# Packing the 78-row last chunk of a CIN layer's products: two matmuls of 117 rows in place of three of 78

**Profile.** The page is one execution under the profiler, slowest core; times in us unless marked ns, Lnnn a source line. Parts: engine busy times, 40 slices in busy tenths (PEclk is TensorE's granted clock), DMA queues, the critical chain, the costliest instruction groups (busy, mean ns, idle before and its releaser), DMA issues.

```text
span 1344.3 us, 22813 instructions
## 1 busy us (share of the span) xinstructions
PE 1275.9 (95%) x6420; PEld 1040.5 (77%) x6420; DVE 1004.8 (75%) x2952; ACT 944.5 (70%) x3093; POOL 953.8 (71%) x988
## 2 busy tenths in 40 slices
PE   4279999999999999999999999999999999999997
PEld 3158888888878878888888878888887888888776
DVE  2059888867897788967888588966899578867870
ACT  2047888757886778867886688867788578866881
POOL 7776888847896778866898578967798245544462
PEclk9679999999999999999999999999999999999998
DMA  6045546653665356635566446644466435653441
GB/s 231 12 106 128 119 105 145 137 113 60 141 146 119 78 107 150 145 81 105 113 141 131 98 81 136 146 103 86 104 151 137 104 74 131 144 125 76 92 83 35
DMA packets 68498, 151.85 MB, mean 113 GB/s; under 512 B 18386, under 2 KB 23770, under 8 KB 68116
## 3 DMA queue, kind: packets, MB, share of 16 engines
q0 software_dynamic: 28416, 86.47, 34.9%
q1 hardware_dynamic: 39956, 63.93, 16.6%
HBM read 10.22 MB, written 0.00 MB: 8 GB/s over the span
## 4 chain that ended last, share of the span: by engine, by line
PE 88%; ACT 4%; POOL 3%; DMA 1%; issue 1%; SPq 1%; DVE 0%; POOLq 0%
PE part L683 22%; PE part L687 21%; PE part L684 20%; PE ps_top L706 5%; PE ps_x L666 4%; PE ps_x L663 4%; PE ps_x L664 4%; PE ps_misc L697 3%; POOL gathered L289 3%; ACT terms L453 2%; PE ps_top L718 2%; ACT pair_sums L435 1%; PE ps_top L727 1%; PE ps_misc L651 1%; PE ps_misc L644 1%
## 5 line engine op out<-in xcount | busy, mean ns | idle before, releaser
L453 ACT ACTIVATE terms<-part,x_t 128x128 f32<-128x128 f32 x2560 | 701.9, 407 | 276.0 <-PE part L687 275.7
L588 DVE SCALAR_TENSOR_TENSOR terms<-part,x_t,terms 128x128 f32<-128x128 f32 x2304 | 643.7, 343 | 150.8 <-PE part L687 140.6
L683 PE MATMUL part<-w_hi,x_hi 128*128 128x512 f32 (+1 forms) x1280 | 512.2, 400 | 0.1
L687 PE MATMUL part<-w_hi,x_lo 128*128 128x512 f32 (+1 forms) x1280 | 498.2, 389 | 0.0
L684 PE MATMUL part<-w_lo,x_hi 128*128 128x512 f32 (+1 forms) x1280 | 497.7, 389 | 0.0
L289 POOL DMA_INDIRECT gathered<-in_tbl,ids x312 | 353.7, 1134 | 71.8 <-issue 54.5
L683 PEld LDWEIGHTS part<-w_hi,x_hi 128*128 128x128 f32 x1280 | 241.0, 188 | 59.9 <-DVE terms L588 11.0
L687 PEld LDWEIGHTS part<-w_hi,x_lo 128*128 128x128 f32 x1280 | 240.7, 188 | 51.3 <-DVE x_lo L565 0.3
L684 PEld LDWEIGHTS part<-w_lo,x_hi 128*128 128x128 f32 x1280 | 241.5, 189 | 45.6
L310 POOL TENSOR_TENSOR terms<-terms 128x640 f32<-128x640 f32 x128 | 200.1, 1573 | 50.8 <-DVE prods L552 37.9
L552 DVE TENSOR_TENSOR prods<-x_shifted,x 117x512 f32<-117x512 f32 (+1 forms) x224 | 159.8, 714 | 57.3 <-DMA x_shifted<-x 57.2
(11 more groups left out here) (55 smaller groups left out, 904.0 us busy)
## 6 DMA issues: line engine op xcount, KB each, us to landing
terms<-terms POOLq DMA_DIRECT2D x128, 640.0 KB, 6.3
x_shifted<-x SPq DMA_DIRECT2D x640, 78.0 KB
gathered<-in_tbl,ids POOLq DMA_INDIRECT x312
x<-x SPq DMA_DIRECT2D x64, 78.0 KB
pair_sums<-in_w SPq DMA_DIRECT2D x1, 2496.0 KB, 9.7
w<-in_w SPq DMA_DIRECT2D x1, 2496.0 KB, 15.9
wt<-in_wt SPq DMA_DIRECT2D x1, 768.0 KB, 17.2
wt<-in_wt SPq DMA_DIRECT2D x1, 512.0 KB, 13.1
```

What stands on the lines that cost most here:

```text
L453: ins = act.activation(terms[p][q][:, unit(i), :], part[:, k * H:(k + 1) * H], ACT.Copy, scale=x0_t[n % 2][:, 2 * p + q, j:j + 1])
L588: dve.scalar_tensor_tensor(out=total, in0=parts[group_of(n, p, c, q) % PARTS][:, k * H:(k + 1) * H], scalar=x0_t[n % 2][:, 2 * p + q, j:j ...
L683: pe.matmul(out, hi, w1_hi[:, f, :], start=True, stop=False)
L687: pe.matmul(out, lo, w1_hi[:, f, :], start=False, stop=True).then_inc(s_part, 1)
```

**Starting point.**

| what | value |
|---|---|
| time, median of 3 runs | 1348.04 us (1346.82 to 1348.29) |
| the profiled execution | 1346.07 us, its span 1344.3 us |
| TensorE matmuls (PE) | 1275.9 us busy, 95% of the span |
| VectorE (DVE) | 1004.8 us, 75% |
| ScalarE (ACT) | 944.5 us, 70% |
| GpSimd (POOL) | 953.8 us, 71% |
| mean granted clock of TensorE | 0.982 |
| loads `x_shifted<-x` on SyncE's queue | 640, of 78 KB each |

**Computes.**

```python
def _cin_layer(X0, Xi, W, b):
    H = W.shape[0]
    F0_, Fi = (X0.shape[1], Xi.shape[1])
    Wr = W.reshape(H, F0_, Fi)
    return jnp.einsum('hjk,bjd,bkd->bhd', Wr, X0, Xi) + b[None, :, None]
X0 = embedded_features            # 1024 x 39 x 16
Xi = X0
for W, b in Ws:                   # three layers of H = 128
    Xi = _cin_layer(X0, Xi, W, b)
    res.append(Xi.sum(axis=2))
z = jnp.concatenate(res, axis=1)
h = jnp.concatenate([z, dense_ctx], axis=1)
h = jnp.maximum(h @ W_top1 + b_top1, 0.0)
h = jnp.maximum(h @ W_top2 + b_top2, 0.0)
y = h @ W_top3
```

**Patch.** The last chunk gets a third place, which holds its first shift a second time. Once, at the start, rows of its weights are moved so that `w0_hi` holds (high, high, low of the first shift) and `w0_lo` holds (high, high, low of the second shift). In each block the first matmul takes all 117 rows of `prods_hi`; for the second, a DMA on SyncE's queue moves the high products of the second shift into the third place of `prods_lo`. The last chunk has then two matmuls in place of three, one load more, and the matmul that ends it waits for that DMA too.

```diff
+LAST0 = CHUNKS0 - 1
+PAIRED = NF * (SHIFTS - 3 * LAST0)
 def shifts0(c):
-    return range(3 * c, min(3 * c + 3, SHIFTS))
+    return range(3 * c, 3 * c + 3) if c < LAST0 else (3 * c, 3 * c + 1, 3 * c)
+def low_rows0(c):
+    return ROWS0 if c < LAST0 else PAIRED
...
+            def move_high(m):
+                k = CHUNKS0 * m + LAST0
+                sp.wait_ge(s_high, k + 1)
+                sp.dma_start(prods_lo[k % 2][PAIRED:ROWS0, :].bitcast(F32),
+                             prods_hi[k % 2][NF:PAIRED, :].bitcast(F32)).then_inc(s_highmoved, 16)
...
+            sp.wait_ge(s_w0lo, 1)
+            sp.dma_start(w0_hi[PAIRED:ROWS0, LAST0, :].bitcast(F32), w0_lo[0:NF, LAST0, :].bitcast(F32)).then_inc(s_w0moved, 16)
+            sp.dma_start(w0_lo[PAIRED:ROWS0, LAST0, :].bitcast(F32), w0_lo[NF:PAIRED, LAST0, :].bitcast(F32)).then_inc(s_w0moved, 16)
             copy_x0(0)
             for k in range(CHUNKS0 + SLOTS):
                 if k == SLOTS:
                     copy_x0(1)
                 load_shifted(k)
+                if k == LAST0 + SLOTS:
+                    move_high(0)
             copy_x0(2)
             for n in range(NB):
...
                         copy_x0(k // CHUNKS0)
                     if k < CHUNKS0 * NB:
                         load_shifted(k)
+                    if i == LAST0 and n + 1 < NB:
+                        move_high(n + 1)
                     if i == CHUNKS0 - 1 and n + 3 < NB and (n + 3) % BLOCKS:
                         copy_x0(n + 3)
...
+            dve.wait_ge(s_w0moved, 32)
+            dve.tensor_copy(w0_lo[0:PAIRED, LAST0, :], w0_hi[0:PAIRED, LAST0, :]).then_inc(s_w0last, 1)
...
-                pe.matmul(ps_x1[:], w0_hi[0:r, c, :], prods_hi[k % 2][0:r, :], start=(c == 0), stop=False)
-                pe.matmul(ps_x1[:], w0_lo[0:r, c, :], prods_hi[k % 2][0:r, :], start=False, stop=False)
-                pe.wait_ge(s_low, k + 1)
-                pe.matmul(ps_x1[:], w0_hi[0:r, c, :], prods_lo[k % 2][0:r, :], start=False,
-                          stop=(c == CHUNKS0 - 1)).then_inc(s_l0, 1)
+                pe.matmul(ps_x1[:], w0_hi[:, c, :], prods_hi[k % 2][:], start=(c == 0), stop=False)
+                if c < LAST0:
+                    pe.matmul(ps_x1[:], w0_lo[:, c, :], prods_hi[k % 2][:], start=False, stop=False)
+                    pe.wait_ge(s_low, k + 1)
+                    pe.matmul(ps_x1[:], w0_hi[:, c, :], prods_lo[k % 2][:], start=False, stop=False).then_inc(s_l0, 1)
+                else:
+                    pe.wait_ge(s_low, k + 1)
+                    pe.wait_ge(s_highmoved, 16 * (m + 1))
+                    pe.matmul(ps_x1[:], w0_lo[:, c, :], prods_lo[k % 2][:], start=False, stop=True).then_inc(s_l0, 1)
```

More of the change, by code:

```diff
@@ L59 @@
 Z2_AT = {i: range(13 * i, 13 * i + 13) for i in range(3)}
+LAST0 = CHUNKS0 - 1
+PAIRED = NF * (SHIFTS - 3 * LAST0)
 def shifts0(c):
-    return range(3 * c, min(3 * c + 3, SHIFTS))
-def rows0(c):
-    return NF * len(shifts0(c))
+    return range(3 * c, 3 * c + 3) if c < LAST0 else (3 * c, 3 * c + 1, 3 * c)
+def low_rows0(c):
+    return ROWS0 if c < LAST0 else PAIRED
 def terms_before(c, chunks):
@@ L148, in build @@
         s_w0lo = sem("w0_lo_ready")
+        s_w0moved = sem("w0_last_low_rows_moved")
+        s_w0last = sem("w0_last_high_rows_copied")
+        s_highmoved = sem("last_products_hi_moved")
         s_bsum = sem("bias_sums_ready")
@@ L414, in high @@
                     act.wait_ge(s_l0, k - 1)
-                r = rows0(c)
-                act.activation(prods_hi[k % 2][0:r, :], prods[k % 2][0:r, :], ACT.Copy).then_inc(s_high, 1)
+                act.activation(prods_hi[k % 2][:], prods[k % 2][:], ACT.Copy).then_inc(s_high, 1)
             def store_x0t(m):
@@ L549, in product @@
                     dve.wait_ge(s_low, k - 1)
-                r = rows0(c)
                 g, blk = divmod(m, BLOCKS)
-                dve.tensor_tensor(prods[k % 2][0:r, :], x0_shifted[0:r, k % SLOTS, :],
-                                  x0[g % 2][0:r, blk * COLS:(blk + 1) * COLS], ALU.mult).then_inc(s_prods, 1)
+                dve.tensor_tensor(prods[k % 2][:], x0_shifted[:, k % SLOTS, :],
+                                  x0[g % 2][:, blk * COLS:(blk + 1) * COLS], ALU.mult).then_inc(s_prods, 1)
             def low(m, c):
@@ L558, in low @@
                 dve.wait_ge(s_prods, k + 1)
-                r = rows0(c)
+                r = low_rows0(c)
                 dve.tensor_tensor(prods_lo[k % 2][0:r, :], prods[k % 2][0:r, :], prods_hi[k % 2][0:r, :].bitcast(F32),
@@ L750, in _ @@
             pe.wait_ge(s_w0lo, 1)
+            pe.wait_ge(s_w0moved, 32)
+            pe.wait_ge(s_w0last, 1)
             for c in range(CHUNKS0):
```

**Outcome.** New time over old: 1.1947, so slower.

The changed kernel takes 1610.16 us (median of 4 runs, 1609.55 to 1610.88) against 1347.91 us: a ratio of 1.1947, 95% interval 1.1927 to 1.1968. The profiled execution took 1609.55 us, its span is 1607.7 us, 263.4 us more than before, and the mean granted clock of TensorE is 0.911 in place of 0.982.

What follows compares the result with a forecast made beforehand. The prediction took TensorE, busy for 95% of the span, to bound the kernel. Its terms, -7 + 118 + 33 + 14 + 2 = +160 us, gave 1508 us; it predicted 1505 us, range 1460 to 1545.

Steps and rivals of the forecast that it cites:

- the main mechanism: Before the last chunk's second matmul: TensorE cannot step over its wait for a transfer queued in order behind SyncE's loads.
- the time that it gave the move to land in first and fourth blocks: In first blocks, landing 3 us after the queue comes free at 723.57; in fourth blocks simply a 2 us wait.
- One matmul less per block is 7 us: Last chunk of layer 0: one matmul less in each of 32 blocks, 0.23 us each, takes 7 us off the path.
- In seven third blocks the move sits in SyncE's queue behind the copies for the next group and 15 loads: Third blocks of seven groups: the move lands near 670.4 us, due at 653.47; about 17 us each, +118 us.
- In first blocks the wait is 4 us: First blocks: queue free at 723.57, landing 3 us later, matmul due at 722.41; 4 us, eight times, +33 us.
- in fourth blocks 2 us: Fourth blocks of seven groups: TensorE waits 2 us for the move each time, +14 us.
- The start costs 2 us: First block of all, where nothing overlaps the transfer: 2 us more.
- The clock: Matmuls behind TensorE's waits: the forecast had no term for a slower clock and counted matmuls at 0.23 us.

**Why the prediction was wrong.**

The direction and the main mechanism were right, the size was not: 1505 us was forecast, with 1545 as the upper end, and 1610.16 us was measured, 262 us above the kernel before. The main cause of the outcome is TensorE's wait for the move of 78 KB that stands between ScalarE's rounding and the second matmul of the last chunk: 218.0 us in 25 of 32 blocks. With the move and its wait left out, and all else kept, the kernel took 1341.14 us. Two steps of the prediction failed: the time that it gave the move to land in first and fourth blocks, and the clock behind the waits, for which it had no term.

- **One matmul less per block is 7 us.** Right: without the move the ratio to the kernel before is 0.996 (0.9945 to 0.9974), 5 us at its middle, 3.5 to 7.4 us by its interval.
- **In seven third blocks the move sits in SyncE's queue behind the copies for the next group and 15 loads, about 17 us each, 118 us.** Right: 16.0 us each, 112.0 us in total. With the move put ahead of those copies in third blocks alone, their waits fell to 10.3 us and the kernel to 1517.59 us.
- **In first blocks the wait is 4 us, since a transfer lands 3 us after its issue began, and in fourth blocks 2 us; 47 us.** This step failed by size: 5.8 and 6.1 us each, 89.0 us. The 3 us were read from copies at a third block's border, and the 2 us from no row. In these blocks the move meets two sums of terms (640 KB each, added by DMA on GpSimd's queue) and the loads of shifted rows, with the DMA engines full; in one fourth block (share 1.07 at 640 to 642 us) it arrived 6.65 us after its issue began. It was not the place in SyncE's queue alone: issued from ScalarE's queue, right behind the rounding, the move still took 10.0 us in a fourth block, first and fourth blocks waited for 88.6 us, and the kernel took 1486.84 us. In that fourth block none of the move's packets went out in the first 4.7 us, while 183 of GpSimd's queue did. With the sums cut to a tenth as well the waits vanished but for 0.6 us at the start, and the kernel took 1345.02 us.

The kernel before had signs of both. At the end of a first block, at 723.57 us, two copies of the same size needed 3.42 us to be issued, where at the end of the fourth block before it they needed 1.53. And in that fourth block the loads held SyncE's queue until 694.4 us, 6.5 us behind the start of the second matmul, so 2 us was too little for a move behind them:

```profile
679.82 14.59 SPq L234 DMA_DIRECT2D x_shifted<-x  x12
...
687.89 0.39 PE L664 MATMUL ps_x<-prods_hi,w_lo 78*128 78x512 f32 x1
...
694.45 1.53 SPq L224 DMA_DIRECT2D x<-x  x2
```

- **The start costs 2 us.** It cost 9.5: the move was put behind all loads that the start issues in one go, to 94.83 us, while TensorE stood from 88.0 us.
- **The clock.** The prediction had no term for it, and this was its largest miss. Of the longer span 263.4 - 218.0 = 45 us are no waits for the move, although 32 matmuls fewer are in it, so the clock cost some 52 us (45 and the 7 that the matmuls gave back, an estimate). In each of these waits or within 1 us behind it the granted clock fell from 1.00 to 0.50 (2.4 to 1.2 GHz), and the first matmuls behind it started 0.43 us apart in place of 0.23. With dummy matmuls in the waits the kernel took 1578.17 us, 32 us less, and what no wait explained fell to 9 us. The Trainium skill ("TensorE: Matmul & The Clock Gate", part 1 on the clock gate) says that an idle array falls to 1.2 GHz and only activity brings 2.4 GHz back. By that rule the loss comes on top of each long wait, and this trace agrees with its 0.50.

In sum, the longer span is 112 us from the place behind the border copies, 89 from slow landing in first and fourth blocks, 17 at three single places (9.5 ahead of the first block of all, 5.3 in one second block, 2.2 in the last third block), and 45 net from the clock and from what little else there is. Against the terms of the prediction, which add up to +160 us, the clock is 52 us more, first and fourth blocks 42 more, the three single places 15 more and the third blocks 6 less: 103 us.

The Trainium skill, in "DMA: Bandwidth & Descriptors", on queues and rings, says that each DMA engine takes its queues in turn, a packet at a time, and that the queues of SyncE and ScalarE are rings on the same engines. The trace agrees that the engines are shared: with its own queue the move took 3.9 us in one block and 10.0 us in another, by what else was in flight. How the turns fall on one engine no run here shows; over all of them, packets of the two other queues moved for 4.7 us and none of the move, which began as the sums ran out.

What stays open is what holds the move's packets back while the sums are in flight, and whether sums in shorter packets would do it less: one run took away 90% of the sums' bytes, none spread them otherwise.

**What to carry to other kernels.**

A saved matmul was worth 0.23 us here; a transfer put in front of one costs all that it takes to be issued and to land, less the time by which it can be started ahead, so ask first what sits before it in its queue at the group borders, and then what else is on the DMA engines when it comes. Take its landing time from the stretch where it will run: the same 78 KB took 2.5 us and 10.0 us here. And count a wait of several microseconds on a busy TensorE for more than its length, for the matmuls behind it start at half the clock: here 218 us of waits brought some 50 us more.

**What the runs showed of the hardware that was not expected.**

- Giving the transfer another queue did not make it land sooner where the sums of terms were in flight: in first and fourth blocks TensorE waited 88.6 us in total with the move on ScalarE's queue and 89.0 us with it on SyncE's. On its own queue its packets did not start for 4.7 us in a fourth block, against 1.6 us with the sums cut to a tenth.
- The issue itself slows too: one DMA issue on SyncE's queue took 2.88 us in a fourth block where the usual one took 0.74 us.
- A wait of about 6 us costs TensorE about as much in clock behind it as one of 16 us. The number of slow matmuls varies from wait to wait (eleven steps of 0.43 us, 605.14 to 609.84 us, after one of 16.00 us; six, 648.63 to 651.19 us, after one of 6.47), but added up from the trace they lost 2.2 us on average behind the seven waits of third blocks, 15.4 to 16.8 us long, and 2.1 us behind the fifteen of first and fourth blocks, 4.3 to 6.9 us long.
